# Windowed attention inside a fused eight-batch kernel: full matmuls placed between the two halves' scores and between the two halves' attend

**Trace summary.** How to read it: one execution, slowest core, us unless ns; L and a number is a source line. 1 busy time by engine, 2 the same in 40 slices (tenths; PEclk the granted TensorE clock), 3 DMA queues, 4 the chain that set the end, 5 groups by cost and what they waited for, 6 DMA issues and landing times.

```text
span 3544.9 us, 156761 instructions
## 1 busy us (share of the span) xinstructions
PE 3125.5 (88%) x64272; PEld 2512.8 (71%) x64272; DVE 2858.2 (81%) x6588; ACT 2678.7 (76%) x4953; POOL 2883.9 (81%) x2552
## 2 busy tenths in 40 slices
PE   3889998988998989898899999898998899999868
PEld 2677777777777777777777777777777777777735
DVE  7788888888888878888887888888887978888746
ACT  3677787877878778777877778787787777787735
POOL 4998888888888888888888888888888888888600
PEclk9999999999999999999999999999999999999999
DMA  3122222222222222222222232222232222222201
GB/s 87 42 71 63 78 73 59 78 64 64 76 74 61 76 62 67 73 75 62 68 64 67 68 85 63 62 68 64 64 86 71 53 75 66 62 62 64 72 25 39
DMA packets 169989, 235.28 MB, mean 66 GB/s; under 512 B 44486, under 2 KB 65476, under 8 KB 169284
## 3 DMA queue, kind: packets, MB, share of 16 engines
q1 hardware_dynamic: 169284, 225.30, 24.2%
HBM read 21.75 MB, written 2.10 MB: 7 GB/s over the span
## 4 chain that ended last, share of the span: by engine, by line
PE 51%; issue 16%; ACT 14%; DVE 13%; POOL 4%; DVEq 0%; ACTq 0%; DMA 0%; POOLq 0%
PE ps L476 12%; PE ps L469 11%; PE ps L575 8%; PE ps L500 6%; PE ps L532 4%; PE ps L520 4%; ACT qk L729 3%; DVE t L970 2%; PE ps L486 2%; POOL qk L1293 2%; POOL qk L1280 2%; DVE roots L996 2%; ACT dsub L750 1%; ACT L826 1%; DVE smax L1080 1%
## 5 line engine op out<-in xcount | busy, mean ns | idle before, releaser
L1280 POOL TENSOR_TENSOR qk<-qk,rot 128x512 f32<-128x512 f32 x768 | 987.1, 1285 | 113.3 <-DVE t L970 85.5
L1283 POOL TENSOR_TENSOR qk<-qk,t 128x512 f32<-128x512 f32 x768 | 990.1, 1289 | 63.4 <-DVE t L970 4.2
L970 DVE TENSOR_TENSOR t<-ps,rot 128x512 f32<-128x512 f32 x768 | 526.5, 686 | 361.0 <-ACT qk L729 360.5
L1293 POOL TENSOR_TENSOR qk<-qk,roots 128x512 f32<-128x512 f32 x768 | 795.5, 1057 | 8.6 <-DVE roots L1042 8.6
L469 PE MATMUL ps<-wqkv_hi,xh 128*128 128x512 f32 x1152 | 569.6, 494 | 58.2 <-ACT qT L784 42.3
L979 DVE TENSOR_REDUCE roots<-sq 128x8 f32<-128x512 f32 x768 | 521.2, 679 | 0.0
L729 ACT ACTIVATE qk<-ps 128x512 f32<-128x512 f32 x768 | 457.0, 595 | 83.6 <-PE ps L469 71.0
L732 ACT ACTIVATE sq<-qk 128x512 f32<-128x512 f32 x768 | 485.5, 632 | 24.4
L476 PE MATMUL ps<-ident,qk 128*128 128x128 f32 x3072 | 465.3, 275 | 9.6 <-POOL qk L1293 9.6
L476 PEld LDWEIGHTS ps<-ident,qk 128*128 128x128 f32 x3072 | 388.2, 142 | 118.0 <-POOL qk L1293 11.8
L469 PE MATMUL ps<-wqkv_hi,xl 128*128 128x512 f32 x1152 | 463.7, 403 | 0.6 <-issue 0.6
(11 more groups left out here) (117 smaller groups left out, 6133.3 us busy)
## 6 DMA issues: line engine op xcount, KB each, us to landing
vw<-v_sb SPq DMA_DIRECT2D x1152, 128.0 KB
vw<-v_sb SPq DMA_DIRECT2D x768, 64.0 KB, 2.1
wqkv_raw<-L_ffn_Wqkv SPq DMA_DIRECT2D x36, 256.0 KB, 3.9
qk<-L_attn_X SPq DMA_DIRECT2D x16, 256.0 KB, 2.9
wo_sb<-L_ffn_Wo SPq DMA_DIRECT2D x6, 512.0 KB, 4.0
out<-t SPq DMA_DIRECT2D x8, 256.0 KB, 2.3
w_raw<-L_ffn_W SPq DMA_DIRECT2D x6, 341.0 KB, 4.4
w_sb<-L_ffn_W SPq DMA_DIRECT2D x12, 57.0 KB
```

Source lines behind the costliest of these rows:

```text
L970: nc.vector.tensor_tensor(t2[:, s, kind, :].rearrange("p (h a d) -> p h a d", a=2, d=DH // 2), x, sin, ALU.mult).then_inc(rotated, 1)
L1280: nc.gpsimd.tensor_tensor(x, x, cos, ALU.mult).then_inc(cos_done, 1)
L1283: nc.gpsimd.tensor_tensor(y, y, t2[:, s, kind, :], ALU.add).then_inc(summed, 1)
L1293: nc.gpsimd.tensor_tensor(x, x, r, ALU.mult).then_inc(normed, 1)
```

**Timings so far.**

| | before |
|---|---|
| median of 3 runs | 3548.73 us (3544.5 to 3555.29) |
| the profiled execution, its own time | 3546.73 us |
| its span | 3544.9 us |
| TensorE (PE) busy | 3125.5 us, 88% |
| GpSimd (POOL) busy | 2883.9 us, 81% |
| VectorE (DVE) busy | 2858.2 us, 81% |
| ScalarE (ACT) busy | 2678.7 us, 76% |
| granted TensorE clock, mean | 0.985 of full |
| chain that ended last | PE 51%, issue 16%, ACT 14%, DVE 13%, POOL 4% |
| the DMA queue that carries instructions, q8 | 513 packets, 8.40 MB |
| instructions in the span | 156,761, of them 64,272 matmuls and 64,272 weight loads |

**Task.**

```python
def attn_layer(x, Wqkv, qs, ksc, Wo):          # x: 8 x 512 x 128, 16 heads of 64
    q, k, v = jnp.split(x @ Wqkv, 3, -1)       # each split into heads
    q, k = l2norm(q) * qs, l2norm(k) * ksc     # then rotary tables on both
    ...
    out = local_attention(q, k, v)             # 32 queries see 64 keys, softmax, times v
    return out @ Wo

def ffn_layer(x, g, bln, W1, b1, W2, b2):
    xn = (x - mu) / jnp.sqrt(var + 1e-05) * g + bln
    a, gate = jnp.split(xn @ W1 + b1, 2, -1)
    return a * jax.nn.gelu(gate, approximate=False) @ W2 + b2

for i in range(DEPTH):
    x = attn_layer(shift_tokens(x), ...) + x
    x = ffn_layer(shift_tokens(x), ...) + x
```

**Modification.** In an even n, the first half's scores go right behind the masks; the second half's come behind the transposes of `o1` and V's projection, and the transposes of the probabilities go from in front of the scores to behind them. In an odd n, the first half's attend goes in front of V's projection, the transposes of the probabilities come up from the end of the list, and the second half's attend stands behind them. Each half waits for its own copied k, or its own copied probabilities, alone. ScalarE's first exponential of an odd n goes behind the copies of q, its square and the transposed q and k. The second transposes of the layer norm go from n = 7 to the end of n = 6, and ScalarE's two copies of their result to the start of n = 7. Two chunks of the feed-forward go from the places (3, 1) and (5, 0) to (5, 0) and (5, 1).

```diff
-        LN_AT, LNM_AT, LNB_AT = 3, 6, 7
+        LN_AT, LNB_AT, XN_AT = 3, 6, 7
...
             if n % 2 == 0:
                 T_USES += [("o0", n), ("o1", n), ("v", n), ("p", n)]
+                if n == LNB_AT:
+                    T_USES.append(("lnb", n))
             else:
                 if n == LN_AT:
                     T_USES.append(("ln", n))
-                if n == LNB_AT:
-                    T_USES.append(("lnb", n))
                 T_USES += [("v", n), ("p", n)]
...
-        A_AT = {(3, 0): 0, (3, 1): 1, (5, 0): 2}
+        A_AT = {(3, 0): 0, (5, 0): 1, (5, 1): 2}
...
-            def scores(g, n):
-
-                wait(pe, ck, unit(g, n, T_LAG) + 1)
...
+            def scores(g, n, h):
+
+                wait(pe, ck, unit(g, n, T_LAG) + h)
...
+            def attend(g, n, h):
+
+                u, tile, s = unit(g, n, A_LAG[1]), tslot(n, A_LAG[1]), slot(n, A_LAG[h], 2)
+                if h == 0:
+                    wait(pe, vw_edge[tile % 2], u // 4 * 32 + 32)
+                    wait(pe, vw_ready[tile % 2], u // 4 * 128 + 128)
+                    wait(pe, o_copied, u - 1)
+                    wait(pe, subbed, at_most(u + 3, NUNITS))
+                wait(pe, cp, u + h)
...
-                    wait(pe, hid_done, (g - 3) * NFC + {4: 2, 6: 3}[n])
+                    wait(pe, hid_done, (g - 3) * NFC + {4: 1, 6: 3}[n])
...
                         transposed_o(g, n, 0)
-                        if live(unit(g, n, T_LAG), NUNITS):
+                        if has_scores:
                             masks(g, n)
+                            scores(g, n, 0)
                         transposed_o(g, n, 1)
                         if live(unit(g, n, V_LAG), NUNITS):
                             project(g, b, layer, n, 2)
+                        if has_scores:
+                            scores(g, n, 1)
                         transposed_p(g, n)
-                        if live(unit(g, n, T_LAG), NUNITS):
-                            scores(g, n)
                         if live(tile_of(g, n), NTILES):
                             output(g, b, layer, n)
+                        if n == LNB_AT and ffn:
+                            wait(pe, xt_normed, g - 1)
+                            transposes(g, "lnb", n, xt[:, :, :].rearrange("p t d -> p (t d)"), tlb)
                     else:
...
-                        if n == LNB_AT and ffn:
-                            wait(pe, xt_normed, g - 1)
-                            transposes(g, "lnb", n, xt[:, :, :].rearrange("p t d -> p (t d)"), tlb)
                         feed_forward(g, b, layer, n, 0)
+                        has_attend = live(unit(g, n, A_LAG[1]), NUNITS)
+                        if has_attend:
+                            attend(g, n, 0)
                         if live(unit(g, n, V_LAG), NUNITS):
                             project(g, b, layer, n, 2)
-                        if live(unit(g, n, A_LAG[1]), NUNITS):
-                            attend(g, n)
+                        transposed_p(g, n)
+                        if has_attend:
+                            attend(g, n, 1)
                         feed_forward(g, b, layer, n, 1)
-                        transposed_p(g, n)
...
                     else:
-                        exponential(g, n, P_LAG)
+                        if n == XN_AT and ffn:
...
+                            nc.scalar.activation(xn, ps[:, t_bank("lnb", LNB_AT), :], ACT.Identity, bias=lnb_sb[:, 0:1], scale=lng_sb[:, 0:1]).then_inc(clb, 1)
+                            act.wait_ge(clb, g - 1)
+                            nc.scalar.activation(xn_hi[:, :], xn, ACT.Copy).then_inc(xnh_ready, 1)
                         if now:
                             square(g, n, 0)
                         copy_qk_transposed(g, n)
+                        exponential(g, n, P_LAG)
...
-                        if n == LNB_AT and ffn:
...
-                            nc.scalar.activation(xn, ps[:, t_bank("lnb", n), :], ACT.Identity, bias=lnb_sb[:, 0:1], scale=lng_sb[:, 0:1]).then_inc(clb, 1)
-                            act.wait_ge(clb, g - 1)
-                            nc.scalar.activation(xn_hi[:, :], xn, ACT.Copy).then_inc(xnh_ready, 1)
                         exponential(g, n, S_LAG)
```

More of the change, by code:

```diff
@@ L486, in masks @@
                     nc.tensor.matmul(ps[:, S_BANK + par, :], ident_b[:, :], mask, start=True, stop=False, skip_group_check=True)
-            def scores(g, n):
-                wait(pe, ck, unit(g, n, T_LAG) + 1)
[L491 to L523, removed]
+            def scores(g, n, h):
+                wait(pe, ck, unit(g, n, T_LAG) + h)
+                base, s = tslot(n, T_LAG) % 2 * 128, slot(n, T_LAG + 1 - h, 2)
+                for hp in range(4):
+                    col = h * 256 + hp * 64
+                    for w in range(4):
+                        for par in range(2):
+                            rows = slice(64 * par, 64 * par + 64)
+                            m = nc.tensor.matmul(ps[WIN * w:WIN * w + WIN, S_BANK + par, col:col + 64],
+                                                 qT[rows, s, hp, WIN * w:WIN * w + WIN], kT[rows, h, hp, base + WIN * w:base + WIN * w + 64],
+                                                 start=False, stop=True, skip_group_check=True)
+                m.then_inc(scored, 1)
@@ new lines, in attend @@
+            def attend(g, n, h):
[6 more added lines that the diff above has]
+                wait(pe, cp, u + h)
+                for hp in range(4):
+                    col = h * 256 + hp * 64
+                    for w in range(4):
+                        for par in range(2):
+                            rows = slice(64 * par, 64 * par + 64)
+                            m = nc.tensor.matmul(ps[WIN * w:WIN * w + WIN, S_BANK + par, col:col + 64],
+                                                 pT[rows, s, hp, WIN * w:WIN * w + WIN], vw[rows, tile % 2, w, (4 * h + hp) * 64:(4 * h + hp) * 64 + 64],
+                                                 start=True, stop=True, skip_group_check=True)
+                m.then_inc(attended, 1)
@@ L603, in body @@
                     if n % 2 == 0:
+                        has_scores = live(unit(g, n, T_LAG), NUNITS)
                         transposed_o(g, n, 0)
-                        if live(unit(g, n, T_LAG), NUNITS):
+                        if has_scores:
                             masks(g, n)
+                            scores(g, n, 0)
                         transposed_o(g, n, 1)
@@ L807, in body @@
                             square(g, n, 1)
-                        if n == LNM_AT and ffn:
+                        if n == LNB_AT and ffn:
                             act.wait_ge(ln_shift, g - 1)
@@ L827, in body @@
                     else:
-                        exponential(g, n, P_LAG)
+                        if n == XN_AT and ffn:
+                            if b == 2 and layer is not None:
+                                act.wait_ge(lnp_in, (layer + 1) * 32)
+                            act.wait_ge(tlb, g - 1)
+                            wait(act, a_done, (g - 2) * NFC)
+                            nc.scalar.activation(xn, ps[:, t_bank("lnb", LNB_AT), :], ACT.Identity, bias=lnb_sb[:, 0:1], scale=lng_sb[:, 0:1]).then_inc(clb, 1)
+                            act.wait_ge(clb, g - 1)
+                            nc.scalar.activation(xn_hi[:, :], xn, ACT.Copy).then_inc(xnh_ready, 1)
                         if now:
```

**Effect.** New time over old: 1.0268, so slower.

The kernel became slower: 3644.19 us (median of 4 runs, 3639.91 to 3650.36) against 3549.48 us, a ratio of 1.0268 with a 95% interval of 1.0245 to 1.029. That is 95 us more.

A forecast was written before the change was run, and what follows sets the result against it. TensorE, busy 88% of the span, was taken to bound the steady part. 3548.7 - 91 (issue gaps) + 16 (later transposes of the probabilities) = 3474 us, range 3405 to 3545; chances 0.76 faster, 0.09 within 0.3%, 0.15 slower.

The forecast's parts named there:

- the standstills for "issue": TensorE's gaps at scores and attend, 140.5 us, read as instructions arriving too slowly; halved bursts were to save 91 us.
- The first step that failed: In TensorE's scores and attend: the change removes no work, only cuts each burst in two; no cost was charged for cutting.
- The second step that failed: TensorE bounds the steady part; in even n the probabilities' transposes come about 1.5 us later, delaying ScalarE's copy and xh: 16 us.
- The third step that failed: Layer norm's copies and the moved chunk put at nothing: xn_lo keeps its place in POOL's list; TensorE waits 6.6 us in eight bodies.
- The strongest way to slower: POOL, 1.5 us late in each of 192 tiles, hands on a third, 96 us; only 40 us of gaps go: about 3605 us.

The follow-up runs named there:

- run 406: Not a run's label: over the whole run of the changed kernel POOL waited 406 us for xh, instead of 279; that kernel took 3644.19 us.

**Why the prediction was wrong.**

**In sum.** The forecast was that shorter standstills for instructions ("issue") would make the kernel 75 us faster; it became 95 us slower. TensorE's standstills for issue did fall, by 131 us over the whole run (177.0 to 45.8). But its standstills for VectorE rose by 107 us (123.5 to 230.7) and its busy time by 123 us (3125.5 to 3248.4): what the gaps gave back was spent waiting for engines that now came late, and the cut itself and a lower clock came on top. The main cause, as the largest part of the loss that the runs can lay to one step of the change, is the scores in halves in n = 2 and 6 (n counts the eight units of a body, one layer of one batch), which make ScalarE late: with the scores whole again in these two, and all else as changed, the loss was 52 us instead of 95.

**What held.** It was forecast that the standstills for "issue" ahead of and inside the bursts of scores and attend would shrink by 91 us of 140.5. They shrank by 105.5, to 35.0 us. That such a gap comes from the arrival of instructions was read from the 16 KB packets of the instruction queue, about one for each 250 matmuls and loads, and from a gap of 2.02 us behind a burst of 1.52; no run shows it by itself. The Trainium skill, in "Runtime: NRT & Kernel Launch", section "Instruction fetch mechanics", says that instructions come in blocks of 256 and that the fetch is hidden; by the traces the block size fits the packets, but standstills of up to 2.4 us in straight code speak against "hidden".

**The first step that failed: that the change removes no work and so adds none.** The halves have twice as many places where small and full matmuls meet. In n = 0, where TensorE waits for nobody, the first half's scores took 0.63 us in front of the second half and 0.81 us in front of full transposes; the masks 0.45 and 0.52 us in front of full and of small matmuls, V's projection 0.78 and 0.87 (means over 42 bodies, to the start of the next stage). Over the run the same records of scores and attend were busy 74 us longer (each burst's modelled end, which overlaps the next stage by about 0.07 us, is counted in). With attend alone in halves the issue gaps of attend gave 43.1 us back and its bursts took 41.9 us more, while issue ahead of the scores rose by 19.5 us and all of TensorE's busy time by 74 us: nothing was won, and that kernel was 0.6% slower than before. The Trainium skill, in "TensorEngine Tiling (Array Packing)", section "Key Properties", says that changing the tiling mode drains TensorE; the trace agrees, by the 0.18 us that a half's scores last longer in front of a full matmul.

**The second step that failed, and the main cause: that TensorE bounds the whole body, with 16 us charged for ScalarE's delay.** ScalarE works its list in order. In the kernel before it had no idle time over 0.1 us at a stretch from the copies of the transposed attend result (oT) in n = 2 through Gelu, two table loads (1.28 us each) and all of n = 3 (means of 37 bodies, those left out in which it also prepares the next layer's weights). In the change the first half's scores stand in front of the o1 transposes, whose copy is the second of the two into oT. ScalarE's table load for Gelu then came 0.87 us later behind TensorE's start of n = 2, while TensorE's own n = 2 was 0.57 us shorter. Over the run ScalarE waited for the oT transposes 289 us instead of 71, more than half of that in n = 4, where TensorE itself came late. In n = 6 the delay goes on through the layer norm's shift to xh, the state rounded by ScalarE, for which POOL waited 2.1 us of a body in n = 7 instead of 1.0 (over the whole run 406 us instead of 279).

The runs bear this out. With the scores alone in halves, at the places of the change, TensorE waited 100.9 us for qT, ScalarE's copy of the transposed q, in n = 3 (42.3 before) and 80.5 us for xn_lo, the part of the layer norm's result that POOL makes, in n = 7 (34.9 before), and the kernel took 3644.06 us, as long as the whole change (3644.19). With the halves in n = 0 and 4 only, and the old order in n = 2 and 6, that became 3563.24 us, 17 us above the kernel before instead of 97. In the full change the same step took the loss from 95 to 52 us (3598.33 us), and TensorE's waits for ScalarE and POOL, taken together, from 114.7 to 43.0 us. With o1 in front of the first half the kernel with the scores alone in halves took 3605.01 us; there ScalarE waited for the transposes of the probabilities instead, 288 us where it had been 125. So the forecast had seen one of the two delays, that of the probabilities behind the scores, and charged 16 us for it, where taking the halves out of n = 2 and 6 gave 79 us back in one kernel and 43 in the other; it missed the other delay, of o1.

TensorE's longest new wait in the changed kernel has another source: 2.17 us in each n = 4 for o_sb, the product of attend that VectorE scales, where it had stood 0.55 us (means of 42 bodies). With the scores alone in halves it was 0.16 us, and with their halves taken out of n = 2 and 6 of the changed kernel it stayed at 2.15. It came with attend alone in halves (1.21 us) and with the exponential's move alone (1.91 us), and stayed at 1.92 with the exponential put back in the changed kernel. So each of the two brings it about without the other; the full change with neither of them was not run.

**The third step that failed: that the layer norm's copies and the moved chunk cost nothing.** Moved alone in the kernel before, layer norm and chunks cost 14 us (3560.57 us). On top of TensorE's new order they cost 33 us: the order alone took 3611.71 us, and with layer norm and chunks moved too, but not the exponential, it was 3645.2 us. Between these two kernels the wait for o_sb in n = 4 grew from 1.60 to 1.92 us, and the granted clock fell there in 20 of 42 bodies, where it had fallen in none.

**A term that the forecast left out: the clock.** At or behind the longer standstills the granted clock fell to its lower level, 1.2 GHz. In the changed kernel 199 us of the run were at that level, before 107, and with the scores alone in halves 283 (summed from the traces' clock records). In the changed kernel 26 of the 46 such stretches began in n = 4, with the scores alone in halves 51 of 71 in n = 3 and 7, where that kernel waits. One stretch of a body ahead of a wait of 2.14 us for o_sb and the two behind it (PEclk is the granted clock as a share of 2.4 GHz):

```profile
core 0: us, PE busy (x) PEld busy (x) DVE busy (x) ACT busy (x) POOL busy (x), PEclk, DMA share, GB/s
1530.00:1536.70 6.70, 5.82 (x151) 4.23 (x149) 4.28 (x13) 6.61 (x12) 5.09 (x6) 1.00 0.09 24
1538.90:1542.30 3.40, 3.38 (x75) 2.29 (x75) 2.90 (x8) 0.60 (x1) 3.32 (x3) 0.61 0.62 169
1542.30:1546.00 3.70, 3.70 (x84) 3.15 (x83) 2.24 (x7) 3.00 (x6) 0.15 (x2) 0.89 0.25 73
```

TensorE's two masks there, behind the wait, took 0.92 us together, in the kernel before 0.60:

```profile
1538.92 0.66 PE L476 MATMUL ps<-ident,o_sb 128*128 128x128 f32 x4 [2.14 <-DVE o_sb L1072]
1539.52 0.92 PE L486 MATMUL ps<-mask_w,ident_b 128*128 128x512 bf16 x2
```

```profile
1496.57 0.66 PE L476 MATMUL ps<-ident,o_sb 128*128 128x128 f32 x4 [0.98 <-DVE o_sb L1071]
1497.16 0.60 PE L486 MATMUL ps<-mask_w,ident_b 128*128 128x512 bf16 x2
```

From the masks to the end of V's projection, n = 4 took 3.39 us in the mean in the changed kernel and 2.61 us in the kernel with TensorE's order alone, which has the same order there, waited 1.6 us and kept its clock: 0.78 us of a body, an estimate of 37 us over 48 bodies.

**The exponential's move was not the cause**, though it shows the most striking new wait (VectorE 106 us). Put back in the changed kernel, it left the time at 3645.2 us; moved alone in the kernel before, it cost 16 us. In both of these kernels TensorE's wait for o_sb was about as long as in the change (95.6 and 96.7 us, in the change 107.4).

**The range.** The strongest way to slower had been put at 3605 us and carried by POOL. POOL did wait longer, but in the changed kernel TensorE waited hardly more for POOL's xn_lo (38.8 us, before 34.9); its new waits are for o_sb in n = 4 (107.4 us, before 34.5) and for the exponential (43.1 us, before none). For qT and xn_lo it waited markedly longer with the scores alone in halves.

**What stays open.** The cause of the 52 us that remain in the changed kernel with the scores' halves in n = 0 and 4 only, in which TensorE's wait for o_sb is unchanged; why attend in halves makes o_sb late was not followed further. Attend's halves, the exponential, and layer norm with the chunks cost 22, 16 and 14 us each alone, which is 51 us, but the parts do not add in general: scores and attend together in halves cost 65 us, less than the scores alone (97). Nor was a kernel tried with o1 and the probabilities' transposes both in front of the first half, nor one with the exponential put back as well as the halves taken out of n = 2 and 6.

**What to carry to other kernels.**

An engine that the chain of waits names most is not the bound in every stage: for each stage that a change touches, ask who else works there without idle time, and whether the new order makes that engine wait. In lists of fixed order, work put in front of a result that another engine copies delays that engine's whole list; results that others wait for go first. Saved standstills of 1 to 2 us count only net of what the cut costs, here about 0.2 us for each further pair of meetings of small and full matmuls (41.9 us over 192 tiles). A move that is cheap alone can be dear on top of another: layer norm and chunks cost 14 us in the old order and 33 us in the new one.

**What the runs showed of the hardware.**

Behind long waits in n = 4 the granted clock fell in some bodies and not in others. In the changed kernel, with waits of 2.1 to 2.5 us for o_sb, it fell to 1.2 GHz in n = 4 of 25 of 42 bodies; V's projection soon behind the wait took over 1.0 us in 22 bodies, up to 1.56, and 0.87 to 1.0 us in 20. With the exponential put back (waits of 1.8 to 2.3 us) it fell in 20 of 42, with the scores' halves in n = 0 and 4 only (2.0 to 2.4 us) in 16, with TensorE's order alone (1.5 to 1.8 us) in none, and V's projection there took 0.87 to 0.88 us in all. So a wait of about 2 us cost a second time, through the clock, in 16 to 25 of 42 bodies, and as often did not.
